# Macaron block with windowed attention on 8 cores: band and carried band joined into one constant of 135 columns

## What was changed

`bandC` and `bandP` become two views of one constant `band` of 136 columns, and VectorE scales it in one operation per half. TensorE then issues one matmul of 135 columns per piece of exponentials, where it issued one of 128 and one of 7. Three results of 135 columns fit into a `SIM` bank; the fourth goes to `ST`, columns 0 to 134 for the first half and 135 to 269 for the second. ScalarE evacuates with three copies in place of two, and VectorE's carry reads from two places.

```diff
--- before.py
+++ after.py
@@ -91,11 +91,10 @@
     al = sb("al", B, F32)
     iw = sb("iw", B, F32)
     ones = sb("ones", 128, F32)
-    bandC = sb("bandC", 128, F32)
-    bandC0 = sb("bandC0", 128, F32)
-    bandP = sb("bandP", 8, F32)
-    bcs = [sb(f"bcs{i}", 128, F32) for i in range(2)]
-    bps = [sb(f"bps{i}", 8, F32) for i in range(2)]
+    band = sb("band", 136, F32)
+    bandC, bandP = band[:, 0:128], band[:, 128:136]
+    band0 = sb("band0", 136, F32)
+    bs = [sb(f"bs{i}", 136, F32) for i in range(2)]
     qc = sb("qc", GT * 7, F32)
     lnc = sb("lnc", DT, F32)
     yc = sb("yc", DT * 7, F32)
@@ -115,6 +114,7 @@
 
     bank = [nc.alloc_psum_tensor(f"bank{i}", [128, 512], F32).ap() for i in range(8)]
     M, O, ST, SIM, IB = bank[0:2], bank[2:4], bank[4], bank[5:7], bank[7]
+    NC = 135
     INF = [IB, SIM[0], SIM[1], IB]
     FIRST = 29
 
@@ -235,7 +235,7 @@
                         base=0, channel_multiplier=-1).then_inc(s_band, 1)
         e.wait_ge(s_ramp, 12)
 
-        e.affine_select(out=bandC0, in_=bandC0, pattern=[[0, 128]], compare_op=ALU.is_ge, fill=0.0,
+        e.affine_select(out=band0, in_=band0, pattern=[[0, 136]], compare_op=ALU.is_ge, fill=0.0,
                         base=-1, channel_multiplier=1).then_inc(s_band, 1)
 
 
@@ -259,10 +259,10 @@
         e.tensor_mul(j8, j8, s8).then_inc(s_ramp, 1)
         e.wait_ge(s_ramp, 10)
         e.tensor_scalar_add(j8, j8, 0.1).then_inc(s_ramp, 1)
-        e.wait_ge(s_band, 2)
-        e.tensor_copy(bandC0, bandC).then_inc(s_ramp, 1)
+        e.wait_ge(s_band, 3)
+        e.tensor_copy(band0, band).then_inc(s_ramp, 1)
         e.wait_ge(s_band, 6)
-        e.tensor_copy(bandC0[:, 0:8], j8).then_inc(s_ramp, 1)
+        e.tensor_copy(band0[:, 0:8], j8).then_inc(s_ramp, 1)
 
 
         def threshold(k, n):
@@ -478,8 +478,7 @@
             e.wait_ge(s_be, t + 1)
             if t >= 2:
                 e.wait_ge(s_qt, t - 1)
-            e.tensor_scalar(bcs[k], bandC0 if t == 0 else bandC, cols["be"][:, sl], None, ALU.mult)
-            e.tensor_scalar(bps[k], bandP, cols["be"][:, sl], None, ALU.mult).then_inc(s_bd, 1)
+            e.tensor_scalar(bs[k], band0 if t == 0 else band, cols["be"][:, sl], None, ALU.mult).then_inc(s_bd, 1)
 
         def at_weighted(b):
 
@@ -568,15 +567,18 @@
         def q_carry(b):
 
             e.wait_ge(s_qe, 2 * b + 2)
-            k = tiles(ST[:, 0:56], 2)
+            near = [tiles(SIM[k][:, 0:3 * NC], 3)[:, :, 128:135] for k in range(2)]
+            last = [ST[:, k * NC + 128:k * NC + 135] for k in range(2)]
             if b:
                 e.wait_ge(s_qf, 3 * b)
                 e.tensor_add(QT[:, :, 0:7], QT[:, :, 0:7], tiles(qc, GT)).then_inc(s_qf, 1)
             else:
                 e.tensor_copy(QT[:, :, 0:7], QT[:, :, 0:7]).then_inc(s_qf, 1)
-            e.tensor_add(QT[:, :, 128:135], QT[:, :, 128:135], tiles(k[:, 0, :], GT)).then_inc(s_qf, 1)
+            e.tensor_add(QT[:, 0:3, 128:135], QT[:, 0:3, 128:135], near[0])
+            e.tensor_add(QT[:, 3, 128:135], QT[:, 3, 128:135], last[0]).then_inc(s_qf, 1)
             e.wait_ge(s_qf, 3 * b + 1)
-            e.tensor_copy(qc, k[:, 1, :]).then_inc(s_qf, 1)
+            e.tensor_copy(tiles(qc, GT)[:, 0:3, :], near[1])
+            e.tensor_copy(qc[:, 21:28], last[1]).then_inc(s_qf, 1)
 
         def at_out(b, q):
 
@@ -756,7 +758,8 @@
                 if i >= 0 and p == 2:
                     for k in range(2):
                         e.wait_ge(s_qt, 2 * i + k + 1)
-                        e.copy(QT[:, :, 128 * k:128 * k + 128], tiles(SIM[k], GT)).then_inc(s_qe, 1)
+                        e.copy(QT[:, 0:3, 128 * k:128 * k + 128], tiles(SIM[k][:, 0:3 * NC], 3)[:, :, 0:128])
+                    e.copy(tiles(QT[:, 3, :], 2), tiles(ST[:, 0:2 * NC], 2)[:, :, 0:128]).then_inc(s_qe, 2)
 
             if i >= 0:
                 e.wait_ge(s_c2, i + 1)
@@ -902,9 +905,8 @@
                 e.wait_ge(s_mr, 2 * b + 2)
                 wait(e, s_qf, 3 * b)
             for gt in range(GT):
-                w = P[k][:, gt * 128:(gt + 1) * 128]
-                e.matmul(SIM[k][:, gt * 128:(gt + 1) * 128], w, bcs[k], start=True, stop=True)
-                inst = e.matmul(ST[:, 28 * k + 7 * gt:28 * k + 7 * gt + 7], w, bps[k][:, 0:7], start=True, stop=True)
+                out = SIM[k][:, gt * NC:(gt + 1) * NC] if gt < 3 else ST[:, k * NC:(k + 1) * NC]
+                inst = e.matmul(out, P[k][:, gt * 128:(gt + 1) * 128], bs[k][:, 0:NC], start=True, stop=True)
             inst.then_inc(s_qt, 1)
 
         def influence(b, q):
```

## What the kernel has to compute

```python
x = x + 0.5 * ffn(layernorm(x), w_up, w_down)      # ternary weights, gelu, 1024 -> 4096 -> 1024
x = x + attn(layernorm(x), guidance)               # x: (8, 4096, 1024), guidance: (512, 1024)
x = x + 0.5 * ffn(layernorm(x), w_up, w_down)

def attn(embeddings, guidance):                    # W = 8
    diffs = embeddings[:, 1:] - embeddings[:, :-1]
    windows = diffs[:, pos - W + k]                # the 8 steps before each position
    mag = norm(windows)
    normed = windows / mag                         # 0 where mag <= 1e-6
    combined = pos_weights * tanh(2 * mag)         # pos_weights = 0.1 + 0.9 * j / 7 over the window
    sims = (normed @ guidance.T) / (norm(normed) * norm(guidance))
    g_weights = softmax(2 * sims)                  # over the 512 guidance vectors
    influence = g_weights @ guidance
    blended = 0.6 * normed + 0.4 * influence
    return sum_k(blended * combined) / sum_k(combined)
```

## The kernel as it stood

| | |
|---|---|
| time, median of 2 runs | 4647.77 us (4647.67 to 4647.88) |
| time of the profiled execution | 4647.24 us |
| its span on the slowest core | 4645.7 us |
| TensorE (matmul) busy | 4229.3 us, 91% |
| VectorE busy | 2653.9 us, 57% |
| ScalarE busy | 1020.0 us, 22% |
| granted TensorE clock | 0.984 of full |
| L906, band products | 256, 57.6 us busy |
| L907, carried products | 256, 37.2 us busy |

### One profiled run, no edit

The page is one execution under the profiler, slowest core; times in us unless marked ns, Lnnn a source line. Parts: engine busy times, 40 slices in busy tenths (PEclk is TensorE's granted clock), DMA queues, the critical chain, the costliest instruction groups (busy, mean ns, idle before and its releaser), DMA issues.

```text
span 4645.7 us, 84692 instructions; the slowest of 8 cores (4634.2 to 4645.7 us)
## 1 busy us (share of the span) xinstructions
PE 4229.3 (91%) x35238; PEld 3634.0 (78%) x35238; DVE 2653.9 (57%) x3547; ACT 1020.0 (22%) x1602; POOL 2.3 (0%) x17
## 2 busy tenths in 40 slices
PE   0095999999999999999999999999999999999979
PEld 0084878788887888888787888878788887878868
DVE  7646565555656555555655555565555656565453
ACT  1221222212122221212222121222222122222201
POOL 0000000000000000000000000000000000000000
PEclk9997999999999999999999999999999999999989
DMA  7300000000000000000000000000000000000000
GB/s 238 105 19 10 1 1 28 1 28 1 28 1 1 28 1 28 1 28 1 1 28 1 28 1 28 1 10 20 1 28 1 28 1 11 18 1 19 1 10 10
DMA packets 64413, 93.51 MB, mean 20 GB/s; under 512 B 1056, under 2 KB 50208, under 8 KB 64032
## 3 DMA queue, kind: packets, MB, share of 16 engines
q1 hardware_dynamic: 64032, 88.08, 6.1%
HBM read 71.30 MB, written 16.78 MB: 19 GB/s over the span
## 4 chain that ended last, share of the span: by engine, by line
PE 69%; DVE 15%; issue 7%; ACT 6%; DMA 1%; SPq 1%; DVEq 1%; ACTq 0%
PE bank L871 18%; PE bank L872 18%; PE bank L855 10%; PE bank L856 10%; PE bank L920 5%; PE bank L894 4%; DVE g_l L333 4%; ACT g L710 3%; DVE g_h L331 2%; DVE sq L301 2%; DVE acc L340 1%; PE bank L822 1%; DVE sq L303 1%; ACT g L731 1%; ACT L731 1%
## 5 line engine op out<-in xcount | busy, mean ns | idle before, releaser
L855 PE MATMUL bank<-xn_h,w8u 128*128 128x256 bf16 x8192 | 1823.4, 275 | 70.7 <-ACT g L731 58.6
L856 PE MATMUL bank<-xn_l,w8u 128*128 128x256 bf16 x8192 | 1823.2, 275 | 0.0
L871 PE MATMUL bank<-g_h,w8d 128*128 128x256 bf16 x8192 | 1802.3, 273 | 13.3 <-DVE g_l L333 13.3
L872 PE MATMUL bank<-g_l,w8d 128*128 128x256 bf16 x8192 | 1801.7, 273 | 0.0
L855 PEld LDWEIGHTS bank<-xn_h,w8u 128*128 128x128 fp8e4 x8192 | 809.5, 99 | 180.7 <-issue 80.4
L871 PEld LDWEIGHTS bank<-g_h,w8d 128*128 128x128 fp8e4 x8192 | 803.3, 98 | 119.5 <-issue 24.3
L856 PEld LDWEIGHTS bank<-xn_l,w8u 128*128 128x128 fp8e4 x8192 | 808.1, 99 | 108.7 <-issue 0.3
L872 PEld LDWEIGHTS bank<-g_l,w8d 128*128 128x128 fp8e4 x8192 | 803.3, 98 | 112.9 <-issue 11.6
L340 DVE TENSOR_TENSOR acc<-acc,g 128x512 f32<-128x512 f32 x480 | 332.5, 693 | 433.9 <-ACT g L710 433.9
L710 ACT ACTIVATE g<-g 128x512 f32<-128x512 f32 x512 | 322.4, 630 | 1169.9 <-DVE g_l L333 1169.9
L356 DVE TENSOR_TENSOR bank<-bank,sS 128x512 f32<-128x512 f32 x128 | 89.6, 700 | 733.4 <-PE bank L872 731.9
(11 more groups left out here) (157 smaller groups left out, 2213.8 us busy)
## 6 DMA issues: line engine op xcount, KB each, us to landing
stage<-wupT SPq DMA_DIRECT2D x8, 2048.0 KB, 26.8
stage<-wdnT SPq DMA_DIRECT2D x8, 2048.0 KB, 10.8
cb<-xT SPq DMA_DIRECT2D x16, 1024.0 KB, 8.8
X<-xT SPq DMA_DIRECT2D x16, 1024.0 KB, 5.7
out<-X SPq DMA_DIRECT2D x16, 1024.0 KB, 5.1
gsT<-guidT SPq DMA_DIRECT2D x1, 2048.0 KB, 19.0
gd<-guid SPq DMA_DIRECT2D x1, 2048.0 KB, 24.3
```

Of the source, the lines that this page charges most:

```text
L855: e.matmul(out, w, xn_h[:, t * B:(t + 1) * B], start=(t == 0), stop=False)
L856: inst = e.matmul(out, w, xn_l[:, t * B:(t + 1) * B], start=False, stop=(t == DT - 1))
L871: e.matmul(out, w, g_h[:, ft, :], start=(ft == 0), stop=False)
L872: inst = e.matmul(out, w, g_l[:, ft, :], start=False, stop=(ft == FT - 1))
```

## On the chip

The edit hardly moved the run time (-0.49%).

The changed kernel takes 4625.5 us in the median, against 4648.2 us of the kernel before in the same comparison: a ratio of 0.9951, 95% interval 0.9936 to 0.9965. (Executions in which one die ran at a lower clock are left out of both.) That is 22.8 us less, within 2%, faster by more than the noise, and inside the range 4615 to 4633 us. The forecast of 4620 us asked for 28 us. The profiled execution took 4623.5 us, with spans of 4613.3 to 4622.0 us on the eight cores; their mean fell from 4641.0 to 4618.3 us, 22.6 us.

The account below looks back on a forecast made before the run. TensorE was taken to set the time where the change acts. A net 1.7 to 1.8 us in each of 16 blocks gave 4647.8 - 28 = 4619.8 us, predicted as 4620 us, between 4615 and 4633.

Parts of the forecast that it names:

- Step 1: TensorE's band products: a 7-column carry product is paid by its weight load, 0.22 us per instruction, not its columns.
- The term for the seven added columns: Each band product on TensorE widened to 135 columns wants 0.225 us against 0.224 us load pace.
- Step 2: Band products: removing eight carry products saves 1.79 us per block, net 1.7 to 1.8 us, 27 to 29 us overall.
- Step 3: Behind the FFN pairs: ScalarE, VectorE and TensorE move forward together, so later waits shouldn't grow much; no size given.
- Step 4: At the carry: ScalarE's third copy, 0.1 to 0.3 us more, and VectorE's extra operations are hidden outside the last block.
- The rival: TensorE loses the gain waiting for VectorE's trees; third copy delays next Gelu 0.3 us per block, to 4653 us; called unlikely.

## Looking back

### Why the prediction was right, and where its gain was too large

The prediction was 4620 us, between 4615 and 4633 us; the kernel took 4625.5 us.

**Main cause, shown.** The kernel became 22.8 us faster because TensorE no longer issues eight separate 7-column float32 products per block, each of which cost as much as a product of 128 columns. The stretch of band products, which nothing overlaps on TensorE, fell from 3.49 to 1.84 us in each of 14 middle blocks. With only the products split in two again, and the merged scaling, new layout, third copy and longer carry kept, the stretch was 3.49 us and the time 0.9998 of the kernel before (0.9986 to 1.0009).

**Step 1, a 7-column product is paid by its load and not by its columns: right as to the columns.** With the products cut to 64 columns an instruction cost 0.216 us, with 135 columns 0.230 us, with 170 columns 0.289 us. Below an estimated 127 columns there is a floor, above it 1.70 ns per column. That the floor is the weight load's was argued from the loads, which start 0.22 us apart; no run changed the load alone. The term for the seven added columns held: at 135/256 of 0.43 us a wide product comes to 0.227 us (the prediction has 0.225), and it took 0.230. The Trainium skill, "TensorE: Matmul & The Clock Gate", section "Back-to-back issue gap", says that the spacing of matmuls in a stream with weight loads is set by both; these three widths agree, with a floor that the columns do not move and a growth beyond it. The Trainium skill, "FP8 and Floating Point Precision", section "TensorE Precision Notes", counts four passes for a true float32 product; four times 135 columns at 2.4 GHz is an estimate of 225 ns by that page, and the run shows 230 ns, though the profile records two passes and not four.

**Step 2, 7 more columns cost at most 0.1 us per block, net 1.7 to 1.8 us: the size was a little off, 1.65 us.** The prediction priced an instruction at 0.224 us from a couple in the middle of the stretch (0.447 us), but the stretch begins with a shorter one (0.37 us), so that 16 instructions took 3.49 us and not 3.58. The distance from the first product to the next FFN product had stood in the timeline, and the prediction itself gives the eight couples 3.5 us in all. And the eight wide ones took 0.230 us each, 0.05 us per block above 0.224. Sixteen blocks at 1.75 us were 28 us; the measured stretches give 14 x 1.65 us in the middle blocks, 1.6 in the first and 1.4 in the last, 26.1 us.

**Step 3, everything moves forward together and later waits do not grow: no wait took the gain back, but the clock was left out.** By the counts of the profiled executions this is the larger part of what was missing. TensorE runs at half clock in some blocks where the second FFN's output products begin, behind two pauses of 0.9 and 1.1 us. In 14 middle blocks a core had 5.4 such stretches before and 7.3 after, at 1.7 us each, so 3.2 us went back, 26.1 - 3.2 = 22.9 us. With the wait of 1.1 us taken away (the two products that sum the Gelu squares issued after the second half of the first output quarter, not after the first half) not one was left on any core, and the time fell by another 35 us. So these stretches go with that wait or with the place of the two products, which moved together; that the change brought more of them is not shown. The Trainium skill, "TensorE: Matmul & The Clock Gate", section "HAM oscillation — how this bites in real kernels", describes a kernel in which each wait of 3 to 5 us for DMA makes the next burst of matmuls start at the lower clock; the trace agrees that waits go ahead of the lower clock, but here they lasted 0.9 and 1.1 us. Why the count rose stays open: it was 6.1 with the products split again, at the old block length, 5.9 with 64 columns and 6.9 with 170, so it does not follow the length of a block, and a part of the rise may be chance. It differs from core to core (5 to 8 after), so it belongs in the range of a forecast.

**Step 4, the third copy and the longer carry are hidden: right.** ScalarE's copies took 1.33 us a block in place of 1.17 us, 0.16 us more where 0.1 to 0.3 were estimated. The influence products waited for the carry once in the whole run, 1.9 us in the last block, as before (1.7 us). With the products split again and these copies and this carry kept, the kernel took 4646.8 us, the old time.

**The rival, that TensorE gives the gain back at later waits and a Gelu is held up: it did not happen, though one line looks like it.** TensorE's wait for Gelu rose from 58.6 to 76.4 us on the slowest core. That rise is no cost: in the place where it grew TensorE used to run one pair at half clock and arrived just as its Gelu was done; at full clock it arrives 1.62 us early and waits. The Gelus there are 5.27 us apart before and 5.28 us after, and a block is as long with such a half-clock stretch as without.

### What to carry to other kernels

Price a small float32 product by its floor, here 0.22 us up to an estimated 127 columns, and look for pairs that share the stationary operand: here one product of 135 columns took 0.230 us, where one of 128 and one of 7 took 0.447 us together. Measure a stretch from its first start to the first start of what follows, not as a multiple of one distance in its middle. Before you call a grown wait a loss, compare the granted clock of the stretch ahead of it; and where short pauses stand close together on TensorE, a half-clock stretch behind them can cost about as much again (moving 1.1 us of waiting away here saved 1.36 us a block and, in about half of the blocks, another 1.7 us).

### What the hardware showed that was not expected

- Half-clock stretches turn up in some blocks and not in others of the same kernel, at the same instruction: on one core four blocks in a row took 269.0, 267.0, 268.9 and 267.2 us, and cores of one execution differ (5 to 8 in 14 blocks).
- The same stretch at half clock is free or costs 1.7 us, depending on whether TensorE would have waited behind it anyway.
- A change of order of two products, which removes a pause of 1.1 us per block, was worth 35 us, more than the change studied here (22.8 us).
